# Layer-1 chunk attention: 16x16 diagonal blocks inverted together, joined by small products

### What is the reference?

```python
decay = cumsum(-exp(A_log) * softplus(x @ Wa.T + dt_bias))        # inside a chunk
L_mask = tril(exp(decay_i - decay_j))
A_strict = strict_lower(-(wk_beta @ wk.T) * L_mask)               # C x C, one for each head and chunk
Tmat = inverse(eye - A_strict)                                    # unit lower triangular
v = Tmat @ v;  wk_cumdecay = Tmat @ (wk_beta * exp(decay))
def step(S, chunk):                                               # S is 16 x 16 for each head
    v_new = v_i - wkc_i @ S
    o_i = rk_i * exp(dec_i) @ S + (tril(rk_i @ wk_i.T) * L_i) @ v_new
    S = S * exp(dec_i[-1]) + (wk_i * dw).T @ v_new
o = rmsnorm(o) * norm_w * silu(x @ Wg.T);  return o @ Wo.T
```

### Which lines change?

It rewrites the stage. The elimination handles the two 16x16 diagonal blocks of each system (4 x 16 in one operation's leading axes, 14 steps of two operations). The block below the diagonal is joined in by three rounds of products for each tile, with an addition between. Two tiles' rounds and maps run ahead of the recurrence; those of the other six between its steps. The maps and the added terms are 32x32 blocks for two heads, and the chunk's decay goes into the map, so that a state is 128x32. The decay masks are added in PSUM ahead of the exponential; beta is brought in through the same exponent. Key copies for the grams are made by ScalarE, the key scaling by VectorE; GpSimd keeps the values' scaling and a few clears. The product for the second half of the values (`V[1]`) waits for `w_ready` and `kd_ready`.

```diff
-                for j in range(1, C1 - 1):
-                    solve_step(j)
-                    if j == 6:
-                        for g in range(4):
-                            own_grams(g)
-                for g in range(2):
-                    scatter_inverses(g)
+                for j in range(1, HC - 1):                       # HC = C1 // 2 = 16
+                    solve_step(j)
+                    if j in (9, 10, 11, 12):
+                        own_grams(j - 9)
+                scatter_inverses(0, 0)
+                scatter_inverses(0, 1)
+                scale_keys(0)
+                upper_blocks(0)
+                scatter_inverses(1, 0)
+                add_rest(0)
+                add_rest(1)
+                scale_keys(1)
+                scatter_inverses(1, 1)
+                mask_maps(0)
+                add_decay(0)
+                for n in range(LAST):
+                    ...
+                    if n < FIRST and k in (2, 3):                # k = n % 8
+                        add_rest(a + k - 2)
+                    if n < FIRST and k == 7:
+                        mask_maps(a // 2)
+                    advance(n)
+                    if n == 7:
+                        upper_blocks(1)
+                    if n < FIRST and k == 7:
+                        add_decay(a // 2)
...
                 def solve_step(j):
-                    w = C1 - 1 - j
-                    x = m.xs
-                    tmp = m.tmp[:, 0:2 * j * w].rearrange("p (g a b) -> p g a b", g=2, a=j)
+                    w = HC - 1 - j
+                    x = m.xs4.rearrange("p (k r) -> p k r", k=4)[:, :, 0:HC * C1].rearrange("p k (j i) -> p k j i", i=C1)
+                    tmp = m.tmp[:, 0:4 * j * w].rearrange("p (k a b) -> p k a b", k=4, a=j)
+                    sc.link(nc.vector.tensor_tensor(tmp, bcast(x[:, :, 0:j, j:j + 1], P, 4, j, w),
+                                                    bcast(x[:, :, j:j + 1, j + 1:HC], P, 4, j, w), ALU.mult))
+                    sc.link(nc.vector.tensor_tensor(x[:, :, 0:j, j + 1:HC], x[:, :, 0:j, j + 1:HC], tmp, ALU.add))
...
                 for h in range(2):                               # the values, V[h]
                     if h == 0:
-                        pe.wait_ge(at_ready, 3)
+                        pe.wait_ge(own_exp, 1)
                     else:
-                        pe.wait_ge(exp_ready, 3)
+                        pe.wait_ge(w_ready, 1)
+                        pe.wait_ge(kd_ready, 1)
...
+                def masked_decays(bank, sums, mask, terms, logs=None):
+                    o = m.ps[:, bank, :].rearrange("p (n c) -> p n c", c=C1)
+                    nc.tensor.matmul(o, sums, terms, start=True, stop=False)
+                    if logs is not None:
+                        nc.tensor.matmul(o.rearrange("p (t h) c -> p t h c", t=2), m.ident[:],
+                                         bcast(logs.unsqueeze(3), P, 2, H1, C1), start=False, stop=False)
+                    return nc.tensor.matmul(o, m.identb, bcast(mask.unsqueeze(1), P, 2 * H1, C1), start=False, stop=True)
...
+                def solve_round(t, k, left, right):              # rounds: xt @ rhs, ek @ half_done, xt @ rest_in
+                    o = round_bank(t, k)
+                    for h in range(H1):
+                        for c in range(NC):
+                            ins = nc.tensor.matmul(o[CH[c], h, :], left[CH[c], t * H1 + h, :], right[CH[c], h, :],
+                                                   start=True, stop=True, tile_position=(c * C1, c * C1))
+                    return ins
...
-                    nc.tensor.matmul(m.ps[:, MB[t % 2], :], m.uw[:, 1, t, :], kd(t).rearrange("p c k -> p (c k)"),
-                                     start=True, stop=True).then_inc(m_done, 1)
+                    for g in range(4):                           # maps(t)
+                        for c in range(NC):
+                            o = m.ps[pair(g), c, t % 2 * 2 * C1:(t % 2 + 1) * 2 * C1]
+                            nc.tensor.matmul(o[:, 0:C1], m.uw[CH[c], 1, t, pair(g)], m.kd[CH[c], t, pair(g)],
+                                             start=True, stop=True, tile_position=(c * C1, g * C1))
+                            ins = nc.tensor.matmul(o[:, C1:2 * C1], m.kd[CH[c], t, pair(g)], m.uw[CH[c], 0, t, pair(g)],
+                                                   start=True, stop=True, tile_position=(c * C1, g * C1))
...
-                    nc.tensor.matmul(chunk(n), m.mt[:, n // NC, n % NC, :], state(n), start=False,
-                                     stop=True).then_inc(chain_done, 1)
-                    if n + 1 < LAST and (n + 1) % (GT * NC):
-                        added(n + 1)
+                    for g in range(4):                           # step(n)
+                        ins = nc.tensor.matmul(m.ps[pair(g), CHAIN, 0:C1], chunk_map(n)[pair(g), :],
+                                               m.state[pair(g), n, :], start=True, stop=True,
+                                               tile_position=(g * C1, g * C1))
+                    ins.then_inc(chain_done, 1)
...
+                def beside(n):
+                    a, k = 2 * (n // (2 * NC)) + 2, n % (2 * NC)
+                    if k == 0:
+                        first_round(a)
+                        first_round(a + 1)
+                    elif k in (1, 2):
+                        second_round(a + k - 1)
+                    elif k in (3, 4):
+                        third_round(a + k - 3)
+                    elif k == 5:
+                        maps(a)
+                        maps(a + 1)
...
-                    nc.vector.scalar_tensor_tensor(out=state(n + 1), in0=state(n), scalar=m.sdecay[:, n:n + 1],
-                                                   in1=chunk(n), op0=ALU.mult, op1=ALU.add).then_inc(s_ready, 1)
+                    nc.vector.tensor_tensor(m.state[:, n + 1, :], m.ps[:, CHAIN, 0:C1], chunk_sum(n),
+                                            ALU.add).then_inc(s_ready, 1)
...
+                nc.vector.tensor_tensor(m.o, INTRA, m.inter, ALU.add).then_inc(osum_ready, 1)
```

More of the change, by code:

```diff
@@ L930, in delta_stage @@
     GT = NT // 2
+    HC = C1 // 2
     FIRST = LEAD * NC
     LAST = NT * NC - 1
-    own = slice(LEAD * P, T)
     CH = [slice(c * C1, (c + 1) * C1) for c in range(NC)]
     halves = [(h, slice(h * HALF, (h + 1) * HALF)) for h in range(2)]
-    Z, SMALL, SD = m.ps[:, 0, 0:2 * NB], m.ps[:, 0, 2 * NB:4 * NB], m.ps[:, 0, 4 * NB:4 * NB + NC1]
+    Z, SMALL, SUMS, SD = m.ps[:, 0, 0:2 * NB], m.ps[:, 0, 2 * NB:4 * NB], m.ps[0:H1, 0, 0:NC1], m.ps[:, 0, 64:64 + NC1]
     GATE, RKT = m.ps[:, 0, 0:OWN * P], m.ps[:, 0, OWN * P:2 * OWN * P]
-    READ, WT = [m.ps[:, 1 + t, 0:P] for t in range(OWN)], m.ps[:, 3, 0:OWN * P]
@@ L940, in delta_stage @@
[L940 to L972, removed]
@@ new lines, in delta_stage, with of_tile, of_group, pair @@
+    XRT, DB, GB, DR = [1, 2], [3, 1, 2, 3], [4, 5, 6, 7], 1
+    KT, V = [2, 3], [1, 2]
+    ROUND, CHAIN = [4, 5, 6], 7
+    MAPS = m.ps[:, 0:NC, :]
+    READ, INTER = m.ps[:, 0:4, 0:OWN * C1], m.ps[:, 0:4, OWN * C1:2 * OWN * C1]
+    INTRA, WT, FINAL = (m.ps[:, b, 0:OWN * P] for b in (4, 5, 6))
+    with signals(nc, "sq_ready ss_ready root_ready z_done abs_ready e_ready xr_ready xr_turned keys_ready "
+                     "decay_ready beta_ready small_done small_ready sums_done sums_ready sd_done sd_ready cut_ready "
+                     "decays_done exp_ready gram_done n_ready own_gram own_exp at_ready keys_turned w_ready kd_ready "
+                     "bed_ready rkd_ready wvj_ready bf_ready v_done vs_ready vb_ready gate_ready rk_turned rk_ready "
+                     "scaled_ident gathered cleared scattered below_ready xt_ready solving first_done first_ready "
+                     "second_done second_ready third_done uw_ready maps_done mt_masked mt_ready chain_done s_ready "
+                     "w_turned wT_ready inter_done inter_ready vnew_ready intra_done osum_ready osq_ready "
+                     "oss_ready oroot_ready o_ready o_turned oT_ready out_done added ch") as (
+            sq_ready, ss_ready, root_ready, z_done, abs_ready, e_ready, xr_ready, xr_turned, keys_ready,
+            decay_ready, beta_ready, small_done, small_ready, sums_done, sums_ready, sd_done, sd_ready, cut_ready,
+            decays_done, exp_ready, gram_done, n_ready, own_gram, own_exp, at_ready, keys_turned, w_ready, kd_ready,
+            bed_ready, rkd_ready, wvj_ready, bf_ready, v_done, vs_ready, vb_ready, gate_ready, rk_turned, rk_ready,
+            scaled_ident, gathered, cleared, scattered, below_ready, xt_ready, solving, first_done, first_ready,
+            second_done, second_ready, third_done, uw_ready, maps_done, mt_masked, mt_ready, chain_done, s_ready,
+            w_turned, wT_ready, inter_done, inter_ready, vnew_ready, intra_done, osum_ready, osq_ready,
+            oss_ready, oroot_ready, o_ready, o_turned, oT_ready, out_done, added, chs):
```

(252 more changed lines are left out.)

383 lines of the change are left out of this document (171 added, 212 removed).

### What does the profiler show before the change?

How to read it: one execution, slowest core, us unless ns; L and a number is a source line. 1 busy time by engine, 2 the same in 40 slices (tenths; PEclk the granted TensorE clock), 3 DMA queues, 4 the chain that set the end, 5 groups by cost and what they waited for, 6 DMA issues and landing times. The chain is left out here.

```text
span 902.3 us, 14048 instructions; the slowest of 8 cores (889.8 to 902.3 us)
## 1 busy us (share of the span) xinstructions
PE 682.2 (76%) x4817; PEld 428.4 (47%) x4817; DVE 527.3 (58%) x1695; ACT 422.7 (47%) x995; POOL 132.9 (15%) x134
## 2 busy tenths in 40 slices
PE   4967888757669888889889888643747759865985
PEld 2432222214446656565556556332725437743773
DVE  3437999998974544546464553278962245524552
ACT  1019999976145564645565564021111135423552
POOL 1210000005610000000000000032444242204220
PEclk9677876756789999999999999958769968867895
DMA  4100000000000000000000000020000010021000
GB/s 95 34 24 1 24 24 24 12 0 9 1 1 10 2 9 2 9 11 1 10 1 11 1 1 2 0 76 2 1 1 2 1 29 1 1 76 28 1 1 6
DMA packets 11173, 12.29 MB, mean 14 GB/s; under 512 B 3552, under 2 KB 8544, under 8 KB 11104
## 3 DMA queue, kind: packets, MB, share of 16 engines
q1 hardware_dynamic: 11104, 11.40, 4.5%
HBM read 11.27 MB, written 0.13 MB: 13 GB/s over the span
## 5 line engine op out<-in xcount | busy, mean ns | idle before, releaser
L843 ACT ACTIVATE prob<-prob,nmax 128x256 f32<-128x256 f32 (+7 forms) x128 | 98.9, 772 | 110.9 <-DVE nmax L755 110.8
L755 DVE CUSTOM_DVE_ANT_0 prob<-ps,pen 128x256 f32<-128x256 f32 (+7 forms) x128 | 91.9, 755 | 60.8 <-PE ps L660 60.1
L284 ACT ACTIVATE yT<-pen,cand 128x1024 bf16<-128x1024 f32 (+1 forms) x124 | 114.1, 924 | 0.6
L679 PE MATMUL ps<-ident,prob 128*128 128x128 f32 x576 | 86.5, 288 | 32.5 <-ACT pT L855 32.5
L660 PE MATMUL ps<-kT,qT 64*128 64x512 f32 (+3 forms) x384 | 85.9, 554 | 23.0 <-DVE nmax L755 22.3
L679 PEld LDWEIGHTS ps<-ident,prob 128*128 128x128 f32 x576 | 63.7, 145 | 52.7 <-ACT prob L843 37.5
L696 PEld LDWEIGHTS ps<-pT,v 128*64 128x64 f32 x1152 | 64.1, 141 | 40.3 <-issue 29.2
L696 PE MATMUL ps<-pT,v 128*64 128x128 f32 x1152 | 80.1, 285 | 1.8 <-DVE pT L767 1.8
L767 DVE COPY pT<-ps 128x128 f32<-128x128 f32 (+3 forms) x96 | 46.8, 488 | 52.8 <-PE ps L679 52.1
L310 DVE TENSOR_SCALAR_CACHE_REDUCE yT<-pen,cand 128x640 bf16<-128x640 f32 (+2 forms) x93 | 62.5, 697 | 0.4
L660 PEld LDWEIGHTS ps<-kT,qT 64*128 64x128 f32 x384 | 33.7, 197 | 52.1 <-DVE nmax L755 31.3
(11 more groups left out here) (338 smaller groups left out, 1343.7 us busy)
## 6 DMA issues: line engine op xcount, KB each, us to landing
pack<-in_packs SPq DMA_DIRECT2D x9, 256.0 KB, 2.6
wst<-in_qkv_packs SPq DMA_DIRECT2D x8, 192.0 KB, 2.3
wqkv<-in_wqkv SPq DMA_DIRECT2D x2, 768.0 KB, 5.5
srelu<-in_rope SPq DMA_DIRECT2D x2, 512.0 KB, 3.7
w<-in_w SPq DMA_DIRECT2D x2, 341.0 KB, 3.0
xp<-in_x SPq DMA_DIRECT2D x1, 512.0 KB, 4.2
wprojT<-in_wprojT SPq DMA_DIRECT2D x1, 512.0 KB, 4.0
wo<-in_wo SPq DMA_DIRECT2D x2, 256.0 KB, 6.0
```

The lines of the kernel that those rows point to most:

```text
L284: nc.scalar.activation(m.junk[:, joff(t):joff(t) + P * (t + 1)], m.pen[:, t, 0:P * (t + 1)], ACT.Sign, bias=m.candf[:, i:i + 1], scale=-1. ...
L679: ins = nc.tensor.transpose(m.ps[:, GB[g % 2], (k - k0) * P:(k - k0 + 1) * P], m.prob[:, u % 4, k * P:(k + 1) * P], m.ident[:])
L755: nc.vector.tensor_tensor_reduce(m.prob[:, u % 4, 0:w], m.psf[:, SB[h] * HALF:SB[h] * HALF + w], m.pen[:, t, 0:w], 1.0, 3.0e38, ALU.add, A ...
L843: nc.scalar.activation(m.prob[:, u % 4, 0:w], m.prob[:, u % 4, 0:w], ACT.Exp, bias=m.nmax[:, u % 4:u % 4 + 1], scale=-1.0, accum_out=m.esu ...
```

### How fast was the old version?

| what | us |
|---|---|
| median of 3 runs | 899.47 (898.43 to 899.51) |
| profiled execution, slowest core | 904.33, its span 902.3 |
| spans of the 8 cores | 889.8 to 902.3 |
| busy in the span: TensorE, VectorE, ScalarE, GpSimd | 682.2, 527.3, 422.7, 132.9 |
| delta stage in the span, from its first operation to the last state | 592.2 to 713.7 |
| the 60 elimination operations, busy: products, sums | 18.0, 16.5 |
| the 31 state operations of the recurrence, busy, and idle before them | 10.8, 35.4 |

### What was expected?

One stage was taken to set the end: VectorE's elimination, then the recurrence between TensorE and VectorE, savings coming out whole. Terms -25 - 5 + 9 + 1 + 0.5 gave about -20 us, so 879 us, range 868 to 889 us.

### Did it help?

Run time went up by 0.7%.

The changed kernel takes 908.03 us (median of 11 runs) beside 899.41 us before (also 11): ratio 1.007, interval 1.0042 to 1.0098. In some executions of either kernel a part of the chip ran at a lower clock; the medians count them, every ratio here leaves them out, and without them the changed kernel's median is 906.9 us. It is slower by 0.7%, some 6 us, where 2.3% faster was forecast; 908 us lies outside the range of 868 to 889 us.

The account below looks back on a forecast made before the run.

Parts of the forecast that it names:

- The elimination loses 25 us: VectorE's elimination: 28 operations of about 0.36 us replace 60, 12 us with own grams and slow ones for 37.4, minus 25 us.
- Ahead of it 5 us go: Before the elimination: mask product, VectorE key copies and GpSimd product go, two wide fp32 products replace one per tile pair; minus 5 us.
- From the elimination to the first state 9 us more, 19 in all: Elimination's end to first state: transposes and key scaling, values' second half, then rounds, maps and the rest; 19 us for 10.1.
- the 5 to 6 read from the old row: Before the first state: TensorE's second half of the values, waiting for the key scaling, was to take 5 to 6 us.
- The recurrence stays as it is, 41 us: TensorE and VectorE recurrence: shorter steps (0.7 for 1.0 us) offset by rounds, maps, additions and masks between them; plus 1 us.
- A round was priced at 0.67 us a tile: TensorE's rounds and maps, before the first state and in the recurrence, priced at 0.67 us a tile from an old profile row.
- The other side: Rival: many small products at 1.2 GHz pay per instruction, each step loses 0.3 us, 904 us; slower by over 0.2%: 0.03.
- the 16 us of rounds and maps: Recurrence: six tiles' rounds and maps on TensorE, 24 times 0.67 us or 16 us; the rival had them double.

### Why was the prediction wrong?

**The main cause.** The time that the smaller elimination saved was given back because TensorE ran out of instructions. The new rounds and maps are 32x32 products that run off faster than their instructions arrive. In the recurrence these came in blocks of 16 KB, about 128 matmuls and 128 weight loads, one in 3.9 us, while TensorE was through a block in about 2 us and then idle for about 2 us: 21 us of idle time in 58 us of recurrence, with no engine to release it. With the rounds written as half as many products of twice the columns, the kernel took 883.0 us, 1.8% less than the kernel before where the changed kernel takes 0.7% more, and the recurrence 43.2 us instead of 58.2. With 26.9 us of wide products added between the small ones, the recurrence took only 3.6 us more, and the kernel no measurable time more (904.4 us). The lower clock isn't the cause: where a block of small products ran at the full clock, it was over in 1.77 us and the gap behind it was 2.66 us, 4.4 us in all. Together they show that instructions were short there, and not TensorE's time.

The Trainium skill, page "Runtime: NRT & Kernel Launch", section "Instruction fetch mechanics", says that instructions come in 16 KiB blocks of 256, fetched by the sequencer's own DMA queue while the current block executes. The trace agrees with the blocks and the queue. The section also holds that the cost of a boundary is mostly hidden, since the sequencer dispatches more slowly than the fetch fills. Here the measurement decides otherwise: a block of 256 instructions was dispatched in about 2 us, and blocks came 3.9 us apart.

Point by point:

- *The elimination loses 25 us, by its 28 smaller operations.* It lost 25.1 (37.1 to 12.0 us). Interpolating VectorE's operations by their elements from the old rows was sound.
- *Ahead of it 5 us go, by products and copies left out.* It was 7.4; the other 2.4 us aren't placed.
- *From the elimination to the first state 9 us more, 19 in all.* It became 25.2 us, 14.9 more. The products for the values' second half took 6.5 us on the path, near the 5 to 6 read from the old row; put into another PSUM bank, so that it could start ahead of the key scaling, it gave 4.3 us, and the stretch fell to 20.9 us. What the sum left out were three gaps for instructions, 0.97, 1.72 and 2.03 us, and 1.2 us in which the second round waited for ScalarE, where a table load of 1.28 us came first.
- *The recurrence stays as it is, 41 us.* This is the step that failed: it became 58.2 us. A round was priced at 0.67 us a tile, from 128 matmuls of 1.35 us that stood alone, at the full clock, after a run of wide products. That such a burst is paid from instructions that have come in beforehand is argued from the two patterns, not shown by a run. Repeated 24 times without a rest, a round costs what its instructions take to arrive: 64 matmuls and 64 loads, half a block, 1.9 us. With 24 times 1.9 for 24 times 0.67 us the term grows by 30 us, an estimate; the recurrence came out 17 us above its forecast, so other waits must have covered the rest. The rest of that sum was fair: with the rounds' instructions cut to a quarter the recurrence took 37.8 us.
- *The other side: each instruction is paid for, at 1.2 GHz, and the time ends at 904 us.* The time was nearly that and the clock was at 1.2 GHz throughout (0.50), so 904 looks like a hit of this rival. It isn't one. That each instruction is paid for was right, but by the pace at which instructions arrived, and a higher clock didn't quicken that. The lower clock by itself takes 128 matmuls from 1.35 to 1.93 us, so by an estimate it would lift the 16 us of rounds and maps to 23 and not to 32; and a step lost next to nothing, as one with nothing but a read beside it took 0.73 us at 0.50. That this sum ends near the measured time is luck. Being slower at all had been given a chance of 3%.

The trace of the kernel before already had the sign, in its one long run of such products (TensorE's timeline, the grams):

```profile
610.45 2.46 PE L1087 MATMUL ps<-yT,wk 32*32 32x64 f32 x229
615.00 0.39 PE L1087 MATMUL ps<-yT,wk 32*32 32x64 f32 x27 [2.09 <-issue]
```

2.09 us of idle time inside a group of like products, released by nothing, with the clock at 1.00. The change turned one such run into many.

What stays open: the stage accounts for 2 to 3.5 of the 6 us by which the kernel is slower. And by what the next block's transfer is set off, since it took 0.9 to 1.4 us itself but came only once in 3.9 us.

### What carries over to other kernels?

Count TensorE's instructions, not only its columns: when a change replaces one wide product by many small ones that run without rest, price them by the pace at which instructions arrive (here 3.9 us for 256, so 15 ns each and 30 ns for a small matmul with its load), and look in the old trace for idle time inside a group of like products. Fewer instructions with more columns each saved time here though the columns moved were the same; wide work placed between small products cost little (3.6 us for 26.9). And a gain on one engine counts only after the engine that takes over has been priced in the new pattern.

### What did the runs show of the hardware?

- TensorE got its instructions in 16 KB blocks: 15 in 58 us, each for about 128 matmuls and 128 loads. A transfer took 0.9 to 1.4 us. The gap began when it had ended or up to 0.6 us sooner, and lasted 1.5 to 2.1 us.
- The pace of blocks didn't follow the clock: 3.6 to 4.2 us from one restart to the next at 0.50, 3.6 to 4.4 us in four blocks at 1.00.
- TensorE's granted clock stayed at 0.50 (1.2 GHz) through 58 us in which it was busy for 32 us; with wide products in the gaps it was busy for 52 of 62 us, at 0.83 in the mean.
- The pace inside a block did follow it: in the kernel before, 128 small matmuls took 1.35 us at 1.00 and 1.93 us at 0.50 (665.25 to 667.18 us, the first tiles' solutions).

```profile
665.25 1.93 PE L1156 MATMUL ps<-yT,pen 32*32 32x32 f32 x128 [17.04 <-DVE pen L1419]
```
